# Batch loop written out, row gathers issued one unit earlier, and chosen tokens picked three units at a time through column groups

### What does this kernel compute?

```python
x = layernorm(x + self_attention(x))
x = layernorm(x + cross_attention(x, ctx, mask))
# experts: B, S, D = 4, 1024, 256;  E, F = 8, 512;  k = S * 2 // E = 256
probs = softmax(einsum('bsd,ed->bse', x, choice_w))
G, I = top_k(swapaxes(probs, -1, -2), k)
x_in = take_along_axis(x[:, None, :, :], I[..., None], axis=2)
h = silu(einsum('bekd,edf->bekf', x_in, w1))
x_mlp = einsum('bekf,efd->bekd', h, w2)
out = zeros_like(x).at[b_idx, I].add(G[..., None] * x_mlp)
return layernorm(x + out)
```

### Which lines change?

The loop of three turns is written out on all engines (waits against registers become waits against constants). In the expert stage GpSimd issues the gather of unit n+4 ahead of the scatter of unit n, where it was that of unit n+3. The tokens of three units are picked together: VectorE makes three one-hot tiles (the third in ctkv), which now stream as moving data, 256 columns at a time, through three column groups of 32 with 32 columns of `picks` as weights; VectorE copies the 96 rows out of PSUM (`take_rows`) and TensorE turns them in two transposes (`pick_turned`) for `take_choice`. The picks of units 3 to 5 in the last cross attention move accordingly. In the last batch SyncE stores pieces 9 and 10 of the cross queries, loads the first stack, then stores 11 and 12 and loads the second, where all four pieces were stored first.

The diff; what is left out has only the same replacement of the loop, and of the tests that went with it, on the other engines.

```diff
@@ -242,8 +242,9 @@
 
 
 LAST_MAX = ORDER_CROSS.index(("smax", SM_CROSS - 1))
-ORDER_LAST = (ORDER_CROSS[:LAST_MAX + 25] + [("pick", n) for n in range(SLOTS, EARLY_PICKS)]
-              + ORDER_CROSS[LAST_MAX + 25:])
+ORDER_LAST = (ORDER_CROSS[:LAST_MAX + 25] + [("pick", 1)] + ORDER_CROSS[LAST_MAX + 25:LAST_MAX + 33]
+              + [("pick turned", 1)]
+              + ORDER_CROSS[LAST_MAX + 33:])
 ORDER_AHEAD, ahead = [], None
 for step in ORDER_CROSS:
     ORDER_AHEAD.append(step)
@@ -367,17 +368,19 @@
             return k_room[:, used[0] - words:used[0]]
 
         BE = B * E
-        picks = room(T * BE * 6 // 2).bitcast(BF16).rearrange("p (t n k) -> p t n k", n=BE, k=6)
+        picks_f = room(T * BE * 6 // 2 + V32 // 2).bitcast(BF16)
+        picks = picks_f[:, 0:T * BE * 6].rearrange("p (t n k) -> p t n k", n=BE, k=6)
         pos = room(T * BE).rearrange("p (t n) -> p t n", n=BE)
         above, equal, chosen = [room(T * BE // 2).bitcast(BF16) for _ in range(3)]
         hit = room(BE)
         tokf = room(2 * SLOTS)
         room(2)
+        picked_rows = room(CAP)
         xg = [room(2 * D).rearrange("p (j d) -> p j d", d=D) for _ in range(SLOTS)]
         xgT = [room(C * CAP).rearrange("p (c j) -> p c j", j=CAP) for _ in range(2)]
         yg = [room(2 * D).rearrange("p (j d) -> p j d", d=D) for _ in range(SLOTS)]
         hT = [room(F // P * CAP).rearrange("p (f j) -> p f j", j=CAP) for _ in range(2)]
-        onehot = [tile[:, :].bitcast(BF16).rearrange("p (t j) -> p t j", j=CAP) for tile in (cosT, sinT)]
+        onehot = [tile[:, :].bitcast(BF16).rearrange("p (t j) -> p t j", j=CAP) for tile in (cosT, sinT, ctkv)]
 
         reached = sb("reached", [P, T, TRIES, E], BF16)
         cand = sb("cand", [P, TRIES + 1, E])
@@ -400,6 +403,8 @@
         s_cr = sem("count_read")
         s_oh = sem("onehot_ready")
         s_pk = sem("picked")
+        s_pr = sem("picked_rows_taken")
+        s_pt = sem("picked_turned")
         s_pe2 = sem("picked_taken")
         s_tk = sem("gather_tokens_ready")
         s_g = [sem(f"gathered{i}") for i in range(SLOTS)]
@@ -497,7 +502,7 @@
 
             def load_x(b):
 
-                if not isinstance(b, int):
+                if b:
                     wait_apart(sp, s_st, (b - 1) * ST_ALL + ST_SELF)
                 sp.dma_start(xTf[:, :, :], a["xT"][bass.ds(b * D, D), :].rearrange("(c p) n -> p c n", p=P)
                              ).then_inc(s_x, 16)
@@ -610,23 +615,32 @@
                     load_x(b + 1)
 
                 wait_apart(sp, s_qx[0], b * 96, s_qx[1], b * 96, s_ql[1], b * 96 + 96)
-                for i in range(9, 13):
-                    mc, half = (i - 9) // 2, (i - 9) % 2
-                    store_piece(b, i, [qx_parts[k, mc * P:(mc + 1) * P, half * N:(half + 1) * N]
-                                       for k in range(3)], N)
-                stored(b, 10)
-                load_stack(qxs[:, :, :], qx_parts, 0, 0, s_qx[0])
+                def store_cross(pieces):
+                    for i in pieces:
+                        mc, half = (i - 9) // 2, (i - 9) % 2
+                        store_piece(b, i, [qx_parts[k, mc * P:(mc + 1) * P, half * N:(half + 1) * N]
+                                           for k in range(3)], N)
+
+                def load_cross(mc):
+                    stored(b, 10 + 2 * mc)
+                    load_stack(heads_of(qst, 1) if mc else qxs[:, :, :], qx_parts, mc, 0, s_qx[mc])
+
                 if more:
+                    store_cross(range(9, 13))
+                    load_cross(0)
 
                     wait_apart(sp, s_ql[0], b * 96 + 96, s_ql[1], b * 96 + 96, s_kl[0], b * 96 + 96,
                                s_kl[1], b * 96 + 96)
                     store_front(b + 1, range(4))
-                stored(b, 12)
-                load_stack(heads_of(qst, 1), qx_parts, 1, 0, s_qx[1])
-                if more:
+                    load_cross(1)
                     stored(b + 1, 3)
                     load_stack(heads_of(qst, 0), q_parts, 0, 0, s_ql[0])
                     store_front(b + 1, range(4, 8))
+                else:
+                    store_cross(range(9, 11))
+                    load_cross(0)
+                    store_cross(range(11, 13))
+                    load_cross(1)
                 load_minus_max(b, NG, cross_rows(0))
                 for g in range(1, NG):
                     if more and g < NG - 1:
...
@@ -836,7 +850,7 @@
             mask_bias(0)
             residual(0)
             split_max(0, 0, 0, SM_SELF // NG)
-            with pool.Fori(0, B - 1) as b:
+            for b in range(B - 1):
                 batch(b, True)
             batch(B - 1, False)
 
@@ -845,14 +859,18 @@
                 pool.wait_ge(s_fz, b + 1)
                 pool.tensor_tensor(frstd[:, b, :], frstd[:, b, :], mhalf[:, :], ALU.pow).then_inc(s_fr, 1)
 
+            def gather_next(n):
+
+                if n == EARLY * E:
+                    pool.wait_ge(s_x2, B * 32 + START)
+                wait_apart(pool, s_tk, n // SLOTS * 2 + 1, s_gt, n - SLOTS + 1 + START)
+                gather(n)
+
+            gather_next(SLOTS)
             for n in range(UNITS):
                 e, b = unit(n)
-                if n + SLOTS < UNITS:
-
-                    if n + SLOTS == EARLY * E:
-                        pool.wait_ge(s_x2, B * 32 + START)
-                    wait_apart(pool, s_tk, (n + SLOTS) // SLOTS * 2 + 1, s_gt, n + 1 + START)
-                    gather(n + SLOTS)
+                if n + SLOTS + 1 < UNITS:
+                    gather_next(n + SLOTS + 1)
 
                 wait_apart(pool, s_tk, n // SLOTS * 2 + 2, s_ye, n + 1 + START,
                            *([s_sc[b], e * 32] if e else []))
...
@@ -1076,7 +1094,9 @@
                     elif what == "ahead":
                         maximum(b + 1, 0, 0, n, False, False)
                     elif what == "pick":
-                        choose(n)
+                        for k in range(SLOTS):
+                            choose(SLOTS * n + k)
+                        take_rows(n)
                 if order is ORDER_NEXT:
                     radix_in_tail(b - 1)
                 elif order is ORDER_LAST:
@@ -1301,18 +1321,26 @@
 
             def choose(n):
 
-                wait_apart(dve, s_pk, n - 1 + START)
+                if n >= SLOTS:
+                    dve.wait_ge(s_pk, n // SLOTS + START)
                 for t in range(T):
-                    ins = dve.tensor_scalar(onehot[n % 2][:, t, :], iota[:, :],
+                    ins = dve.tensor_scalar(onehot[n % SLOTS][:, t, :], iota[:, :],
                                             pos[:, t, column(n):column(n) + 1], None, ALU.is_equal)
                 ins.then_inc(s_oh, 1)
 
+            def take_rows(q):
+
+                dve.wait_ge(s_pk, q + 1 + START)
+                dve.tensor_copy(picked_rows[0:V32 * slots_of(q), :],
+                                PS[0:V32 * slots_of(q), pick_bank(q), 0:CAP]).then_inc(s_pr, 1)
+
             def take_choice(q):
 
                 m, half = slots_of(q), q % 2
-                wait_apart(dve, s_pk, q * SLOTS + m + START)
-                dve.tensor_copy(picked[:, 0:m, :, :].rearrange("p b j c -> p (b j c)"),
-                                PS[:, pick_bank(q), 0:m * 2 * COLS]).then_inc(s_pe2, 1)
+                dve.wait_ge(s_pt, q + 1)
+                dve.tensor_copy(picked[:, 0:m, :, :],
+                                PS[:, pick_bank(q), CAP:CAP + 2 * SLOTS * V32].rearrange(
+                                    "p (j b c) -> p b j c", j=2, c=V32)[:, 0:m, :, 0:COLS]).then_inc(s_pe2, 1)
                 dve.wait_ge(s_pe2, q + 1 + START)
                 col = lambda c: picked[:, 0:m, :, c]
                 tokf3 = tokf[:, 0:2 * m].rearrange("p (b j) -> p b j", j=2)
@@ -1332,12 +1360,14 @@
                 made[0] = EARLY * RADIX_STEPS
                 dve.wait_ge(s_pu, b * ST_ALL + ST_SELF)
                 cols, done = slice(0, EARLY * E), EARLY * TURNS
+                link_r(dve.memset(picks_f, 0.0))
                 routing_open(cols)
                 picks_of(cols)
                 routing_ties(cols, done + 1)
                 routing_places(cols, done + 2)
                 for n in range(SLOTS):
                     choose(n)
+                take_rows(0)
                 take_choice(0)
                 scatter_tokens(0)
 
...
@@ -1449,6 +1479,8 @@
                     routing_ties(cols, done + n + 1)
                 elif n == TURNS + 1:
                     routing_places(cols, done + n + 1)
+                if k == slots_of(q + 2) - 1 and (q + 2) * SLOTS < UNITS:
+                    take_rows(q + 2)
                 gated(n)
                 if k == SLOTS - 1 and (q + 1) * SLOTS < UNITS:
                     scatter_tokens(q + 1)
...
@@ -1581,6 +1613,8 @@
                         count(COUNT_BANK, (b - 1) * TURNS + n + 1)
                     elif what == "pick":
                         pick(n)
```

(61 more changed lines are left out.)

### What does the profiler show before the change?

How to read it: one execution, slowest core, us unless ns; L and a number is a source line. 1 busy time by engine, 2 the same in 40 slices (tenths; PEclk the granted TensorE clock), 3 DMA queues, 4 the chain that set the end, 5 groups by cost and what they waited for, 6 DMA issues and landing times.

```text
span 1922.4 us, 31643 instructions
## 1 busy us (share of the span) xinstructions
PE 1650.6 (86%) x10280; PEld 821.1 (43%) x10280; DVE 1202.1 (63%) x2124; ACT 888.1 (46%) x1582; POOL 428.8 (22%) x543
## 2 busy tenths in 40 slices
PE   7499989797999797979997979899985879898974
PEld 3023325444333254443332554433333547777763
DVE  5577736756777567567775675677767534653433
ACT  2077783341777633427776334277752431111112
POOL 4300004302000043020000530200003202555553
PEclk9599999897999998979998989799997997999987
DMA  5700002723000027230000272200003014454484
GB/s 178 175 5 1 2 19 73 189 48 95 1 2 2 28 74 180 53 89 1 2 1 28 83 180 53 81 2 2 2 1 99 20 45 117 98 103 106 97 221 120
DMA packets 108290, 128.61 MB, mean 67 GB/s; under 512 B 17245, under 2 KB 81757, under 8 KB 108125
## 3 DMA queue, kind: packets, MB, share of 16 engines
q1 hardware_dynamic: 95836, 109.71, 20.9%
q0 software_dynamic: 12288, 16.79, 5.2%
HBM read 84.49 MB, written 40.79 MB: 65 GB/s over the span
## 4 chain that ended last, share of the span: by engine, by line
PE 58%; issue 13%; DVE 10%; DMA 5%; ACT 4%; POOL 4%; SPq 2%; DVEq 0%; ACTq 0%; POOLq 0%
PE banks L1640 12%; PE banks L1606 11%; PE banks L1550 10%; PE banks L1878 3%; PE banks L1891 3%; DMA kst<-x_rows,tok_g 2%; PE banks L1517 2%; PE banks L1541 2%; POOL acc_rows L805 2%; PE banks L1730 2%; PE banks L1590 2%; ACT nmT L948 1%; PE banks L1544 1%; PE banks L1788 1%; PE banks L1610 1%
## 5 line engine op out<-in xcount | busy, mean ns | idle before, releaser
L940 ACT ACTIVATE pT<-banks 128x512 f32<-128x512 f32 x1184 | 645.2, 595 | 275.4 <-PE banks L1606 168.9
L1102 DVE TENSOR_REDUCE nmf<-banks 128x1 f32<-128x1024 f32 x512 | 606.5, 1221 | 183.4 <-PE banks L1550 181.6
L1606 PE MATMUL banks<-qst,kst 99*128 99x512 bf16 x1024 | 351.9, 391 | 17.4 <-DMA qst<-nmT 7.0
L1550 PE MATMUL banks<-kst,qst 96*128 96x512 bf16 x1024 | 327.6, 404 | 34.5 <-DMA kst<-k_parts 23.0
L1640 PE MATMUL banks<-pT,V 128*32 128x512 f32 x2048 | 276.4, 611 | 17.3 <-ACT oT L928 12.3
L1606 PEld LDWEIGHTS banks<-qst,kst 99*128 99x128 bf16 x1024 | 96.2, 98 | 314.2 <-ACT pT L940 188.5
L766 POOL CAST nmp<-nmf 128x16 bf16<-128x16 f32 x64 | 12.7, 199 | 843.7 <-DVE nmf L1102 528.4
L1550 PEld LDWEIGHTS banks<-kst,qst 96*128 96x128 bf16 x1024 | 98.8, 101 | 148.8 <-issue 38.1
L1009 ACT ACTIVATE kst<-banks 128x512 f32<-128x512 f32 x64 | 38.1, 598 | 242.5 <-PE banks L1878 242.5
L1097 DVE TENSOR_REDUCE nmf<-banks 128x4 f32<-128x616 f32 x128 | 99.8, 798 | 74.8 <-PE banks L1544 68.0
L948 ACT ACTIVATE nmT<-banks 6x1024 bf16<-6x1024 bf16 x64 | 64.8, 1013 | 141.7 <-PE banks L1590 139.7
(11 more groups left out here) (193 smaller groups left out, 2262.6 us busy)
## 6 DMA issues: line engine op xcount, KB each, us to landing
qst<-q_parts SPq DMA_DIRECT2D x48, 256.0 KB, 6.1
kst<-k_parts SPq DMA_DIRECT2D x48, 256.0 KB, 4.4
qst<-in_w SPq DMA_DIRECT2D x16, 512.0 KB, 6.5
qxs<-in_w SPq DMA_DIRECT2D x16, 512.0 KB, 4.9
q_parts<-kst SPq DMA_DIRECT2D x48, 128.0 KB, 2.4
qxs<-qx_parts SPq DMA_DIRECT2D x24, 256.0 KB, 5.0
qst<-qx_parts SPq DMA_DIRECT2D x24, 256.0 KB, 5.6
kst<-in_xT SPq DMA_DIRECT2D x4, 1024.0 KB, 5.1
```

Source lines behind the costliest of these rows:

```text
L940: act.activation(pT[:, n % RING_P, :], PS[:, banks[what, n], :], ACT.Exp, scale=scale).then_inc(s_ex, 1)
L1102: dve.tensor_reduce(nmf[:, m % 2, j, t:t + 1], scores.rearrange("p a n -> p (a n)"), AX.X, ALU.max, negate=True).then_inc(s_smu, 1)
L1550: ins = pe.matmul(pair[:, half, :], qst[0:KQ, h, t * P:(t + 1) * P], kst[0:KQ, h, half * N:(half + 1) * N], start=True, stop=True)
L1606: ins = pe.matmul(ps, kst[0:KM, head, kc * P:(kc + 1) * P], qst[0:KM, head, cols], start=True, stop=True)
```

### What were the times without the change?

| | us |
|---|---|
| time, median of 3 (lowest, highest) | 1919.73 (1914.57, 1921.86) |
| profiled execution, its own time | 1924.2 |
| span of its profile | 1922.4 |
| busy over the span: TensorE, VectorE, ScalarE, GpSimd | 1650.6, 1202.1, 888.1, 428.8 |

### Faster or slower?

Run time went down by 2.9%.

The kernel takes 1863.63 us (median of 4, 1861.24 to 1864.61) where the kernel before takes 1918.83 us beside it: 55.2 us less, ratio 0.9712 with a 95% interval of 0.9691 to 0.9734. The profiled execution's own time is 1864.3 us, its span 1862.4 us. Forecast were 1877 us, 1863 to 1893: the measured time lies inside that range by 0.6 us, at its lower end.

A forecast was written before the change was run, and what follows sets the result against it. The prediction took TensorE's waits, at back edges, for gathered rows and for the last batch's first query stack, to be on the path; 10.5 + 27 + 1 + 4 = 42.5 us less gives 1877 us, range 1863 to 1893.

The forecast's parts named there:

- the sign: Whole kernel: faster by over 0.5% at chance 0.96, within 0.5% at 0.02, slower at 0.02.
- Gathers: Expert stage: gathers issued ahead of the scatter take 24 of 30.5 us of TensorE waits, plus 3 us from the clock.
- The fear that every third unit: Expert stage: each third unit's tokens still come behind the gated output, so some wait stays; no separate size given.
- Picks: Three-unit picks cost about the same TensorE time as before; 1 us gained in the last cross attention, otherwise nothing.
- Loads of the last batch's query stacks: Last batch: first query stack's load, issued ahead of pieces 11 and 12, starts at about 1470.4 instead of 1474.38: 4 us.
- Loop: Both back edges: written out, 2 x 4.7 = 9.5 us saved, plus about 1 us of slower transposes behind the pauses.
- The other side: Written-out code pauses for instructions some ten times and each third unit's token path eats the gather's gain: 1932 us.

### Why the time fell by 55 us and not by 42

The main cause is that rows are gathered one unit earlier, ahead of the scatter that waits for the gated output. With that alone taken back the kernel took 1897.24 us instead of 1863.63, 33.6 us of the 55.2, and TensorE's waits for gathered rows rose from 4.9 us to 29.9. The forecast had the sign right, and the gathers first and the loop second in size. Its total of 42.5 us was short by 12.7, from two terms: the picks (forecast 1 us, measured 8.1) and the gathers (27 and 33.6). The measured 1863.63 us is just inside the forecast range, whose lower end was 1863.

- **Gathers, forecast 27 us, measured 33.6.** The chain before ran from `expert_out` over gating, two scatters of 1.6 us, a gather of 1 us and a landing of 2.8 us back to TensorE. The forecast took 24 of the 30.5 us of waits; 25.6 went. What was too small was the price of a wait beyond its length, put at 3 us: with the gathers late TensorE was busy 8.4 us longer for the same matmuls (270.5 against 262.1 us). Part of this is that four transposes take 0.66 us of the chain behind a wait and 0.44 us when they follow a matmul, which in 22 waits is an estimated 4.8 us. Another part is the clock: past the first 16 us of the stage the granted clock was 0.79 in three stretches of 8 us, each behind such a wait (of 2.6, 2.2 and 2.7 us), and stayed at 1.00 throughout with the gathers early; the matmuls of `hidden` took 3.9 us longer in all. The fear that every third unit, whose tokens are made behind the gated output, would keep much of the wait did not come true: four waits are left, the longest 2.1 us.

- **Picks, forecast 1 us, measured 8.1. This step was wrong, in two ways.** It called TensorE's time in the expert stage even. By its own figures it was not: three times 0.54 us, 1.6 in all, against 0.9 and two transposes at 0.16 leaves 0.4 us, and there are nine picks of three units in the stage, about 3.5 us that were put at nothing. The 24 matmuls took 1.05 us and the two transposes 0.17 of the chain, and with the picks as before TensorE was busy for 264.3 us of the stage instead of 261.7. The forecast also did not ask what a pick waits for. In the kernel before, a one-hot tile was wanted in every unit that picks, between its `hidden` and its `expert_out`, at the end of a VectorE chain: gating (0.87 us), the copy of the turned rows (0.60), a search step, the one-hot tile (1.76), as measured with the old picks. The waits for gathered rows mostly covered that chain: TensorE waited for one-hot tiles only 2.0 us. With the gathers early and the picks as before it waited about 6 us for them, the expert stage was 6.8 us longer, and in its first units the chain of waits ran through VectorE. Picked three at a time, two units of three want no tile, and TensorE waits 0.8 us. Part of this gain comes without the early gathers, as far as the traces tell: with the gathers late the stage was 4.2 us shorter with the new picks than in the kernel before (301.7 against 305.9 us), with the gathers early 6.8. The times agree: with only the gathers taken back the kernel still took 22.6 us less than the kernel before on that chip (1897.24 against 1919.88), and loop and loads account for 14.8 of them. In the last cross attention the old picks cost 3.6 us instead of the 1 us forecast, 1.5 of it a wait for a one-hot tile and 2.1 more busy time of TensorE.

- **Loads of the last batch's query stacks, forecast 4 us, measured 5.4.** With all four pieces stored first the load of the first stack began at 1458.79 instead of 1451.50 and TensorE stood 8.24 us before the first cross scores. The mechanism, a load that starts too late, was right. The start moved by more than the 4 us read off, since the second pair of pieces now follows the first by 11 us (1444.62 and 1455.74), where in the kernel before it was 6.6 (1464.38 and 1470.97): TensorE waited 5.0 us instead of 1.8 for the routing ahead of the products these pieces are made of. What the forecast did not see is that the load is not the only thing there. In the changed kernel TensorE stands 5.68 us ahead of the new picks for the third one-hot tile, and the picks end at about the time at which the load is in. With the old picks and the new order of stores it stood 3.91 us for the load instead, and the scores came no later (48.1 against 48.5 us after the turned result). So load and picks now end together; no run shows what one of them alone, made earlier, would gain.

- **Loop, forecast 10.5 us, measured 9.4.** In the kernel before TensorE sat idle 5.85 and 6.12 us ahead of the transposes of the attention's result, where without a back edge it is 1.0 us, a wait for ScalarE. The pauses are TensorE's own: with its loop alone restored both were there (5.55 and 5.54 us), with the other four engines' loops restored there was none (1.00 us). The 32 transposes behind a pause took 5.09 and 5.04 us in the kernel before instead of 3.69, 2.8 us in all where 1 was forecast; the granted clock over the 6 us behind the first pause was 0.77, and there it was 1.00 in the changed kernel. The Trainium skill, "Runtime: NRT & Kernel Launch", section "Instruction fetch mechanics", says that a taken branch to a target outside the window of fetched pages forces a fetch before execution goes on. The traces agree so far as they go: the pause is there only where TensorE jumps back, and the queue that carried 80 instruction packets with TensorE written out carried 90 with its loop. What the time of the pause is made of, no run shows. The idle time beyond 1.0 us and the slower transposes come to 12.7 us in the kernel before, nearly all of the 14.1 us between the two traces at the back edges. With TensorE's loop restored in the changed kernel they come to 12.3 us again, but the two stretches grew by 8.2 only; what gave 4 us back within them, no run shows either.

- **The other side.** That three bodies of code would bring pauses for instructions did not happen: the program written out runs 27,223 instructions instead of 31,643, "issue" fell from 13% to 6% of the chain, and TensorE's longest wait of that kind from 6.1 us to 1.0. The 1932 us given for this case is not the sum of what it names: ten pauses of 5 us and the gathers' 27 us lost would be 1954.

Taken back one by one the parts cost 33.6, 8.1, 5.4 and 9.4 us, 56.5 in all for 55.2 measured. By the ratios to the kernel before on the same chip they come to about 31, 7, 3 and 8 us, 49 in all, each ratio with an interval of 4 to 5 us to either side, so only the gathers' part is clear of it by the ratios alone. For the picks, the loop and the loads the four times of each run lie wholly above those of the changed kernel (1861.24 to 1864.61 us), and the traces show the waits that came back. One more thing stays open: TensorE's loop alone cost 4.4 us and the others' 1.3, which do not add up to the 9.4 of all five; the stretches with an edge give 8.2 us for TensorE alone and 7.6 for all.

The self attention of the last batch, which has no back edge, took 213.1 us before the change and 210.0 after. This is not shown to be the change's work: the same stretch of the batch before it, written out, also took 213.1 us in the run with the gathers late and 212.9 in the run with the old picks, at a granted clock of 0.93 with TensorE busy for 199 us, where it is 0.94 and 196 us in the changed kernel. So two executions of the same code differ by as much.

### What carries over to other kernels?

When the wait that sets a stage is taken away, ask which chain stood hidden behind it: follow each operand of the bounding engine back by its releasers, since an edit whose worth in that engine's own time looks small (the picks) may also be what keeps the next chain off the path. And multiply a small difference per step by the number of steps before calling it nothing. On an engine that issues its work in order, put first what depends on old results (the next gather) and last what depends on the newest (the scatter). A hardware loop here cost its back edge on the engine that bounds the kernel, and the matmuls at the start of the body paid for the pause again by running slower.

### What did the runs show of the hardware?

- With its own back edge TensorE stood for 5.5 us ahead of its next matmul, 1.0 us of which is there without an edge too; back edges on the other four engines added nothing to that 1.0 us. Behind the pause the granted clock was 0.76 over 6 us, and 32 transposes took 5.06 us instead of 3.69.
- Three matmuls with 32 columns of weights each, put into three column groups, start together, and the next three some 0.11 us later. The timeline of the changed kernel:

```profile
1623.73 0.27 PE L1727 MATMUL banks<-cosT,kst 128*32 128x256 bf16 x1 [0.24 <-issue]
1623.74 0.28 PE L1727 MATMUL banks<-sinT,kst 128*32 128x256 bf16 x1
1623.74 0.28 PE L1727 MATMUL banks<-ctkv,kst 128*32 128x256 bf16 x1
1623.84 0.27 PE L1727 MATMUL banks<-cosT,kst 128*32 128x256 bf16 x1
```

  The Trainium skill, "TensorE: Matmul & The Clock Gate", section "Why this matters for your kernels", says that outputs at separate groups of 32 PSUM partitions let small matmuls run at the same time; the trace agrees, with 24 of them in 1.05 us.
- Behind a wait of 2.6 us for gathered rows the granted clock fell to 0.79 over 8 us, and the 16 matmuls of `hidden` took 5.14 us of the chain instead of 3.46.
- Four f32 transposes of 128x128 take 0.66 us of the chain behind a wait for a DMA and 0.44 us behind a matmul.
